# Output transposes as 64-token row tiles, one semaphore for V's moves, and a new order of work on four engines

**Profile.** The page is one execution under the profiler, slowest core; times in us unless marked ns, Lnnn a source line. Parts: engine busy times, 40 slices in busy tenths (PEclk is TensorE's granted clock), DMA queues, the critical chain, the costliest instruction groups (busy, mean ns, idle before and its releaser), DMA issues. The chain is left out here.

```text
span 1024.6 us, 40447 instructions; the slowest of 8 cores (1009.5 to 1024.6 us)
## 1 busy us (share of the span) xinstructions
PE 906.5 (88%) x16852; PEld 648.5 (63%) x16852; DVE 750.8 (73%) x1571; ACT 626.0 (61%) x1091; POOL 668.8 (65%) x1127
## 2 busy tenths in 40 slices
PE   3799999999999999899998595799899999899995
PEld 1466676666776666566667384366666677566674
DVE  4487877877788777778777474678778778778774
ACT  2356776776777766557667142366666667666672
POOL 3787776876867766777864040686766766777760
PEclk9799999999999999999999797899999999999998
DMA  7722153242414313141311002631434243343220
GB/s 207 200 68 63 48 149 85 69 121 51 127 45 134 104 47 108 49 122 44 85 45 45 0 3 77 182 87 44 126 84 138 64 113 105 100 138 85 60 71 9
DMA packets 59950, 89.76 MB, mean 88 GB/s; under 512 B 10876, under 2 KB 30584, under 8 KB 58104
## 3 DMA queue, kind: packets, MB, share of 16 engines
q1 hardware_dynamic: 59768, 87.18, 31.4%
HBM read 36.89 MB, written 0.20 MB: 36 GB/s over the span
## 5 line engine op out<-in xcount | busy, mean ns | idle before, releaser
L589 PE MATMUL psum<-f_w_qkv,xT 128*128 128x512 f32 x580 | 305.7, 625 | 9.0 <-DVE f_crossed L923 3.2
L921 DVE TENSOR_TENSOR f_qk<-psum,f_turn_tables 128x512 f32<-128x512 f32 x192 | 131.8, 687 | 108.6 <-ACT f_squares L818 99.5
L1127 POOL TENSOR_TENSOR f_qk<-f_qk,f_rnorm 128x512 f32<-128x512 f32 x192 | 198.7, 1045 | 14.6 <-POOL f_qk L1114 0.5
L1108 POOL TENSOR_TENSOR f_qk<-f_qk,f_crossed 128x512 f32<-128x512 f32 x94 | 119.5, 1272 | 95.3 <-DVE f_crossed L923 95.3
L923 DVE TENSOR_TENSOR f_crossed<-psum,f_turn_tables 128x512 f32<-128x512 f32 x192 | 130.8, 681 | 0.0
L589 PEld LDWEIGHTS psum<-f_w_qkv,xT 128*128 128x128 f32 x580 | 95.1, 197 | 52.2 <-issue 30.9
L1114 POOL TENSOR_TENSOR f_qk<-f_qk,f_crossed 128x512 f32<-128x512 f32 x98 | 124.5, 1271 | 4.7 <-DVE f_crossed L923 4.7
L818 ACT ACTIVATE f_squares<-psum 128x512 f32<-128x512 f32 x94 | 56.2, 598 | 86.1 <-PE psum L589 86.1
L696 PE MATMUL psum<-v_win,f_pT 64*32 64x65 f32 x6016 | 85.3, 225 | 21.4 <-issue 21.1
L729 PE MATMUL psum<-f_oT,f_w_o 128*128 128x128 f32 x752 | 95.4, 280 | 4.6 <-ACT f_oT L867 2.3
L729 PEld LDWEIGHTS psum<-f_oT,f_w_o 128*128 128x128 f32 x752 | 87.5, 191 | 11.2 <-ACT f_oT L867 7.2
(11 more groups left out here) (136 smaller groups left out, 1696.8 us busy)
## 6 DMA issues: line engine op xcount, KB each, us to landing
v_win<-v_tok SPq DMA_DIRECT2D x282, 130.0 KB, 2.7
f_w_qkv<-in_Wqkv SPq DMA_DIRECT2D x12, 1024.0 KB, 6.0
v_win<-v_tok SPq DMA_DIRECT2D x188, 65.0 KB, 2.1
f_w_qkv<-in_Wqkv SPq DMA_DIRECT2D x12, 512.0 KB, 6.9
f_w_o<-in_Wo SPq DMA_DIRECT2D x12, 512.0 KB, 5.2
f_w<-in_W SPq DMA_DIRECT2D x12, 341.0 KB
f_qk_scales<-in_qk_scales SPq DMA_DIRECT2D x12, 128.0 KB, 3.1
pair_masks<-in_pair_masks SPq DMA_DIRECT2D x1, 1536.0 KB, 11.5
```

Of the source, the lines that this page charges most:

```text
L589: nc.tensor.matmul(bank, xT[:, column(t):column(t) + P], w_qkv[:, l % 2, at:at + 512], start=True, stop=True).then_inc(full, 1)
L921: dve.tensor_tensor(by_head(qk[:, i % 2, c, :]), by_head(bank), cos.unsqueeze(1).broadcast_to([P, 8, DHEAD]), ALU.mult)
L1108: pool.tensor_tensor(qk[:, i % 2, 2 * half, :], qk[:, i % 2, 2 * half, :], crossed[:, 2 * half, :], ALU.add).then_inc(q_added, 1)
L1127: return pool.tensor_tensor(rows, rows, spread(rnorm[:, at:at + 8], [P, 8, DHEAD]), ALU.mult)
```

**Old kernel.**

| what | value |
|---|---|
| median of three runs | 1023.24 us (1022.5 to 1025.58) |
| the profiled execution's own time | 1026.4 us |
| its span in the trace (slowest core) | 1024.6 us |
| spans of the 8 cores | 1009.5 to 1024.6 us |
| TensorE busy (matmul) | 906.5 us, 88% |
| TensorE busy (weight load) | 648.5 us, 63% |
| VectorE busy | 750.8 us, 73% |
| GpSimd busy | 668.8 us, 65% |
| ScalarE busy | 626.0 us, 61% |
| granted TensorE clock, mean of the slowest core | 0.961 |
| K's second transposes of one tile start, and those of the next | 300.19 us and 318.15 us |

**Reference program.**

```python
def attn_layer(x, Wqkv, qs, ksc, Wo):
    q, k, v = jnp.split(x @ Wqkv, 3, -1)
    ...
    q = l2norm(q) * qs
    k = l2norm(k) * ksc
    q = q * cos * scale + rotate_half(q) * sin * scale
    k = k * cos * inv + rotate_half(k) * sin * inv
    out = local_attention(q, k, v)
    return out @ Wo
def ffn_layer(x, g, bln, W1, b1, W2, b2):
    xn = (x - mu) / jnp.sqrt(var + 1e-05) * g + bln
    a, gate = jnp.split(xn @ W1 + b1, 2, -1)
    return a * jax.nn.gelu(gate, approximate=False) @ W2 + b2
for i in range(DEPTH):
    x = attn_layer(shift_tokens(x), ...) + x
    x = ffn_layer(shift_tokens(x), ...) + x
```

**Modification.**

- The output's transposes are issued as 16 of 64 tokens x 128 columns in place of 8 of 128 x 128. The row halves (0 to 63 and 64 to 127) take turns, and each half has a PSUM bank of its own. `turn_output` does both banks in one call, and `evac_o` evicts one 64-token half at a time.
- The moves of V into its window tile count on one semaphore in place of two.
- The orders of TensorE, ScalarE, VectorE and GpSimd, and that of the shared banks, are new. The Wo product and the transpose of the residual's sum are now in the same step as the V products of their tile. The loops end two steps earlier.
- TensorE's wait on `lowered` ahead of the scores is gone.

```diff
-        self.steps = range(-3, self.count + 4)
+        self.steps = range(-3, self.count + 2)
...
-        v_moved = [sem(f"v_moved_{half}") for half in range(2)]
+        v_moved = sem("v_moved")
...
-                    wait(pe, lowered, 2 * plan.wholes[i])
                     wait(pe, o_done, plan.of_part(i, 0) - len(PARTS))
...
-                for moved in v_moved:
-                    pe.wait_ge(moved, V_MOVES * plan.wholes[i + 1])
+                pe.wait_ge(v_moved, 2 * V_MOVES * plan.wholes[i + 1])
...
-            def turn_output(i, half):
+            def turn_output(i):
...
-                bank = tenant(f"OT{half}", i)
+                banks = [tenant(f"OT{part}", i) for part in range(2)]
                 pe.wait_ge(o_done, plan.of_part(i, 1))
-                for j in range(4):
-                    at = (4 * half + j) * P
-                    last = nc.tensor.transpose(bank[:, j * P:(j + 1) * P], o_tok[:, at:at + P], ident[:])
-                last.then_inc(full_of("OT0"), 1)
+                for n in range(8):
+                    for part in range(2):
+                        rows = slice(64 * part, 64 * part + 64)
+                        last = nc.tensor.transpose(banks[part][:, n * 64:(n + 1) * 64], o_tok[rows, n * P:(n + 1) * P], ident[rows, rows], tile_position=(64 * part, 0))
+                        if n == 7:
+                            last.then_inc(full_of("OT0"), 1)
...
             for i in plan.steps:
+                turn_k(i - 1, 0)
+                turn_k(i - 1, 1)
+                scores(i - 1, 0)
+                ffn_columns(i - 2)
                 scores(i - 1, 1)
-                times_wo(i - 2)
-                project(i, "v", 0)
-                ffn_tokens(i - 2)
-                turn_probs(i - 1, 0)
-                project(i, "v", 1)
-                turn_probs(i - 1, 1)
-                times_v(i - 1, 0)
-                ffn_columns(i - 2)
-                times_v(i - 1, 1)
                 ffn_up(i - 2, 0)
                 ffn_up(i - 2, 1)
                 ffn_up(i - 2, 2)
-                turn_k(i, 0)
+                project(i, "v", 0)
                 ffn_down(i - 2)
+                project(i, "v", 1)
+                turn_probs(i - 1, 0)
+                project(i + 1, "k", 0)
+                turn_probs(i - 1, 1)
+                times_v(i - 1, 0)
+                times_v(i - 1, 1)
+                project(i + 1, "q", 0)
                 turn_q(i, 0)
-                turn_output(i - 1, 0)
-                project(i + 1, "q", 0)
-                project(i + 1, "k", 0)
-                turn_k(i, 1)
-                scores(i, 0)
+                turn_output(i - 1)
+                project(i + 1, "k", 1)
+                turn_q(i, 1)
+                times_wo(i - 1)
                 project(i + 1, "q", 1)
-                turn_q(i, 1)
-                project(i + 1, "k", 1)
-                turn_output(i - 1, 1)
+                ffn_tokens(i - 1)
...
-            def evac_o(i, half):
+            def evac_o(i, part):
...
-                bank = filled(f"OT{half}", i)
-                at = (i - plan.groups[plan.group_of[i]][0]) * P
-                nc.scalar.activation(oT[:, 4 * half:4 * half + 4, at:at + P], bank.rearrange("p (j t) -> p j t", j=4),
+                bank = filled(f"OT{part}", i)
+                at = (i - plan.groups[plan.group_of[i]][0]) * P + 64 * part
+                nc.scalar.activation(oT[:, :, at:at + 64], bank.rearrange("p (n t) -> p n t", n=8),
                                      ACT.Copy).then_inc(oT_done, 1)
```

The new order of VectorE (the other two engines' lists are permuted in the same way):

```diff
             for i in plan.steps:
+                normalise_tokens(i - 2)
+                norm_k(i, 1)
+                norm_q(i, 1)
+                top_of(i - 1, 0)
+                top_of(i - 1, 1)
+                lower(i - 1, 0)
+                gated(i - 2, 0)
+                gated(i - 2, 1)
+                gated(i - 2, 2)
+                lower(i - 1, 1)
+                ffn_residual(i - 2)
+                rotate_q(i, 1)
+                rotate_k(i + 1, 0)
+                normalise_output(i - 1, 0)
+                normalise_output(i - 1, 1)
+                rotate_q(i + 1, 0)
+                norm_q(i + 1, 0)
+                rotate_k(i + 1, 1)
+                attention_residual(i - 1)
+                moments_of(i - 1)
+                norm_k(i + 1, 0)
```

More of the change, by code:

```diff
@@ L332, in tenants_of_step @@
         order = [
[L333 to L338, removed]
+            ("KT0", i - 1),
+            ("KT1", i - 1),
             ("XN", i - 2),
-            ("V", i - 1),
             ("H0", i - 2),
@@ L343, in tenants_of_step @@
             ("H2", i - 2),
-            ("KT0", i),
+            ("VP0", i),
             ("FO", i - 2),
+            ("VP1", i),
+            ("PT0", i - 1),
+            ("PT1", i - 1),
+            ("V", i - 1),
             ("QT0", i),
             ("OT0", i - 1),
-            ("KT1", i),
+            ("OT1", i - 1),
             ("QT1", i),
-            ("OT1", i - 1),
+            ("WO", i - 1),
+            ("XT", i - 1),
         ]
@@ L551, in move_v @@
                 own = 0 if s == 0 else WINDOW
-                sp.dma_start(into[own:own + WINDOW, 0, :], now[0:WINDOW, :]).then_inc(v_moved[half], 16)
-                sp.dma_start(into[WINDOW - own:2 * WINDOW - own, 0, :], before[P - WINDOW:P, :]).then_inc(v_moved[half], 16)
+                sp.dma_start(into[own:own + WINDOW, 0, :], now[0:WINDOW, :]).then_inc(v_moved, 16)
+                sp.dma_start(into[WINDOW - own:2 * WINDOW - own, 0, :], before[P - WINDOW:P, :]).then_inc(v_moved, 16)
                 for b in range(1, BLOCKS):
-                    sp.dma_start(into[:, b, :], now[WINDOW * (b - 1):WINDOW * (b + 1), :]).then_inc(v_moved[half], 16)
+                    sp.dma_start(into[:, b, :], now[WINDOW * (b - 1):WINDOW * (b + 1), :]).then_inc(v_moved, 16)
             load_rest_of_first_layers(sp)
@@ L830, in evac_v @@
                 bank = filled(f"VP{half}", i)
-                wait(act, v_moved[half], V_MOVES * plan.wholes[i])
+                wait(act, v_moved, 2 * V_MOVES * plan.wholes[i])
                 into = v_tok[:, i % 2, half, :].rearrange("p (j x) -> p j x", x=VALUES)[:, :, 0:DHEAD]
@@ L891, in _ @@
             for i in plan.steps:
[L892 to L911, removed]
+                gelu(i, 2)
+                exps(i + 1, 0)
+                exps(i + 1, 1)
+                evac_v(i + 2, 0)
+                evac_p(i + 1, 0)
+                square_k(i + 3, 0)
+                evac_p(i + 1, 1)
+                evac_v(i + 2, 1)
+                square_q(i + 3, 0)
+                evac_q(i + 2, 0)
+                evac_o(i + 1, 0)
+                evac_o(i + 1, 1)
+                square_k(i + 3, 1)
+                evac_q(i + 2, 1)
+                evac_k(i + 2, 0)
+                square_q(i + 3, 1)
+                evac_k(i + 2, 1)
+                evac_ffn_columns(i + 1)
+                gelu(i + 1, 0)
+                gelu(i + 1, 1)
         @block.vector
@@ L1156, in _ @@
             for i in plan.steps:
-                scale_q(i + 1, 1)
[L1158 to L1167, removed]
+                scale_k(i, 0)
+                scale_k(i, 1)
+                add_k(i + 1, 0)
+                add_q(i + 1, 0)
+                ln_root(i - 1)
+                fold(i + 2)
+                add_k(i + 1, 1)
+                root(i + 1)
+                scale_q(i + 1, 0)
+                add_q(i + 1, 1)
+                scale_q(i + 1, 1)
 def window_attention(nc, dram, const, base, xT, psum):
```

**Predicted.** TensorE was taken to bound the steady part, by its work per tile and any wait the new order opens. Sum: 1023 + 33 - 13 + 8 - 3 - 5 = 1043 us, 80% range 1014 to 1062.

**After the run.** Change in run time: +2.6%.

The changed kernel takes 1049.94 us (median of 4 runs, 1044.34 to 1052.84), the kernel before 1022.87 us beside it: a ratio of 1.0256, 95% interval 1.0203 to 1.0308. In a few executions of the kernels told of here the cores of one die were granted a lower clock and took longer; ratios and intervals leave these out, medians keep them.

The account below looks back on a forecast made before the run.

Parts of the forecast that it names:

- The new wait ahead of the output's transposes: TensorE waits for VectorE's normalised output: 1.96 us needed, 1.30 us of other work, about 0.7 us a tile, 33 us in all.
- The old wait taken off: All TensorE's waits for VectorE's normalised output in the kernel before, 13.4 us in 31 places, subtracted from the new wait.
- The row tiles: Sixteen output transposes of 64 rows in place of eight full ones: 0 to 20 us saved over 47 tiles, 5 likeliest.
- Tighter neighbours: Output's eviction before Wo, residual before the token transpose, K's eviction before the scores: 0 to 0.4 us a tile, 8 us.
- Shorter waits elsewhere: Waits in other places of the kernel get shorter and give perhaps 3 us back.
- The single semaphore for V: Counting the moves of V on one semaphore costs nothing visible.
- groups were said to start without a gap: In the steady part TensorE's next groups start without a gap, so TensorE bounds the kernel.
- 3.9 us of other work ahead of the output's transposes: TensorE work that the kernel before puts ahead of the output's transposes; the new order was put at 1.30 us.

**Why the prediction came near the time and missed the main cause.**

The kernel did get slower, by 27 us of device time where 20 were forecast. But the largest cause stood nowhere in the sum: the new order puts the two scores groups of a tile close together right behind the weight loads of later layers, and where the next instructions are fetched late among those loads, TensorE stands in the middle of the scores until they come. In one tile of the changed kernel the loads of q's, keys' and values' weights were issued at 794.9 and 795.3 us and the scores began at 797.8; TensorE stopped in their midst for 4.89 us, no packet of the instruction queue arrived among 1.71 MB of other transfers, and it went on 1.3 us after the end of the next one. With all work kept and only the weight loads issued after the scores, the kernel took 1014.77 us against 1049.94, a ratio of 0.9889 to the kernel before. With the loads of later layers left out altogether it took 1013.16 us; the same cut took the kernel before only from 1024.05 to 1016.25. So about 35 of the changed kernel's microseconds hang on when the loads are issued, more than the whole 27 of the slowdown; in the mean of the cores, over the executions that the ratios count, it is 27 (1035.1 to 1008.5 us). With its loads moved the changed kernel is faster than the kernel before by 1.1% (interval 0.4 to 1.9%), but the kernel before wasn't run with its own loads moved, and without late loads the two orders have the same mean span. The loads alone aren't it either: in the kernel before 20 of the 94 scores groups on each core had over 1 MB of transfers beside them, against 30 in the changed kernel, and none paused. There the two groups of a tile start 3.6 us apart, in the new order 1.15 us. That this closeness is the other half of the cause is the likely reading; no run pulled the two groups of the changed kernel apart.

Point by point:

- *The new wait ahead of the output's transposes* (VectorE needs 1.96 us, TensorE has 1.30 us of other work, 33 us over 47 tiles). Right in its mechanism and near in size: 0.60 us for each tile, 27.5 us in the mean of the cores, and 26.0 us in 43 places on the slowest.
- *What it is worth.* The forecast took the wait as time of the kernel. With the normalising multiplication cut short, the wait fell to 6.6 us in the mean, but the kernel only went from 1049.94 to 1040.83 us, and its mean span in the profiled executions from 1032.9 to 1032.1, as the pauses in the scores rose by 13 us. The likely reason, which no run isolates, is that a wait ahead of a late instruction fetch is partly free: the fetch isn't sooner because TensorE is.
- *The old wait taken off* (13.4 us). Measured from start to start it was 19.3 us in the mean, as the profile counts the modelled end of a matmul as busy. It went away wholly. The new wait grew by 25.8 us (from 1.7 to 27.5) and the old one fell by 19.3, some 6 us net and not 20: the difference of the two terms was forecast three times too large.
- *The row tiles* (0 to 20 us saved, 5 likeliest, on the ground that weight loading would set the pace at 53 ns for each tile). Too cautious: they take 0.64 us for 16, 40 ns each, against 0.88 for the full ones, so 0.24 us a tile and 11 us in all. Putting the full transposes back raised the mean span by 10.8 us in the profiled executions, about 4 of them in pauses in the scores, and by 7.9 over all that the ratios count.
- *Tighter neighbours* (8 us more, shared by three). Near in total, but nearly all of it in one: the Wo product waited 3.6 us for the evicted output, the token transpose 3.4 us for the residual, where they had waited 2.3 and 2.9 (slowest cores). The gap ahead of the scores, where the weight load waits for K's eviction, grew from 9.4 to 13.9 us in the mean. That makes some 6 us.
- *Shorter waits elsewhere* (3 us back). Of that order: the largest waits for GpSimd's k and q fell from 13.8 to 8.3 us and that for the probabilities from 5.9 to 3.5, while that of the projections for VectorE rose from 3.2 to 5.5, some 6 us net (slowest cores).
- *The single semaphore for V*. It wasn't tried alone, so what it cost or gave isn't shown. The V products' pauses fell from 20.4 to 13.5 us, but the order around them is new too.

The step that failed is the one that wasn't there. The prediction said that in the steady part only TensorE's work and its waits for VectorE count. The profile before already had the sign against it: the V products stood for 21 us, 13 times, with "issue" as the cause, and in the very tile whose groups were said to start without a gap the feed-forward products stood for 0.52 us:

```profile
PE psum L696 <- issue: 21.1, 13, 2.8
```

```profile
313.79 0.60 PE L763 MATMUL psum<-f_xnT,f_w 128*85 128x128 f32 x4 [0.52 <-issue]
```

The prediction passed both by, and its 3.9 us of other work ahead of the output's transposes hold the 0.52. It was instruction supply, and a new order decides anew which group is hit and what the DMA engines carry at that moment. That the forecast of 1043 us still came near the 1050 is luck in part: +20 us for waits that are worth 6, an 11 us gain taken for 5, and 23 us of pauses and clock (17.1 and 5.9 in the mean of the cores) missing.

**What to carry to other kernels.**

A wait that the profile calls "issue", inside a group of many short matmuls, is to be asked for the instruction queue: look whether a large load was issued just before. When an order of work is changed, groups of small tiles can come to stand back to back, and the loads move against them: keep such groups apart, as the kernel before did, or issue large weight loads behind them, which was tried here and gave 35 us. And before a wait is priced at its length, see what TensorE will meet next: here 21 us less of waiting gave 9 us of device time, and under 1 us in the mean span of the profiled executions.

**What the runs showed of the hardware.**

- TensorE's instruction fetch can be held up by ordinary data transfers: in the changed kernel's scores pauses of 1.7 to 5.1 us with 1.2 to 2.1 MB beside them, and none over 1.3 us with the loads away. Each of the 973 pauses over 0.45 us in scores and V products, in eight kernels, ended 1.1 to 1.7 us after the end of an instruction packet. The page counts 136 instruction packets and 2.23 MB on the slowest core, 16.4 KB each. The Trainium skill, "Runtime: NRT & Kernel Launch", section "Instruction fetch mechanics", says that instructions come in blocks of 16 KiB, which agrees, and that crossing a block's end is mostly hidden. In number that agrees too, 19 pauses over 0.45 us in scores and V products on each core for 136 packets; but those that aren't hidden cost 4.89 us for one on the slowest core. How the packet is queued among the others the trace doesn't show: that it is served late is seen, the place where it waits stays open.
- Where two scores groups of 64 small matmuls start 1.15 us apart, they pause even with the late loads left out: 12.1 us in the mean, against 1.6 us in the old order, where they start 3.6 us apart and don't pause behind loads either (20 groups on each core with over 1 MB beside them). That the closeness is the cause is likely but not shown, as the rest of the order differs too.
- The lower clock follows long pauses: on each core of the changed kernel 4.9 of 5.9 pauses of over 2 us in scores and V products had a stretch at 1.2 GHz begin in them or within 5 us behind them (mean of the cores; with the loads away there is nearly no such pause, 0.1), and the matmuls stretched by it cost 20.8 us, against 12.8 with the loads away.
- Sixteen transposes of 64 rows by 128 columns, the row halves in turn and each in its own bank, take 0.64 us where eight full ones take 0.88, in two groups of four.
